# First layer of a three-layer graph network: which engine weights the gathered rows

## The chip, the cores and the metric

The kernel runs on one core of one Trainium2 chip. The metric is the device time of one execution in microseconds (us). Three runs of the kernel before took 2169.46, 2162.60 and 2162.24 us; their median, 2162.6 us, is the time that the change is measured against. The profiled execution is one more run; it took 2169.49 us, with a span of 2167.7 us from its first to its last instruction.

## The reference

A graph of 3125 nodes with 256 features and 53125 edges, sorted by their destination, passes through three attention layers: two of the first network (4 heads of 64 columns, then 1 head of 256) and one of the second (8 heads of 32, with edge features). The first layer is what matters here:

```
xW      = (x @ W).reshape(n, heads, out_ch)
alpha_s = sum(xW * a_src, -1);  alpha_d = sum(xW * a_dst, -1)
e = leaky_relu(alpha_s[src] + alpha_d[dst], 0.2)
m = segment_max(e, dst);  w = exp(e - m[dst])
z = segment_sum(w, dst)
out = segment_sum(xW[src] * (w / z[dst])[:, :, None], dst)
```

For each edge the row of its source is fetched, multiplied by one weight per head, and added up over the edges of a destination. The product of row and weight is the operation that the change deals out anew. The sums are divided by z afterwards, per node, so the row is multiplied by w alone.

## The kernel before

The 53125 edges are cut into 440 slots of 128 edges, each slot with destinations in one block of 128 nodes. Eleven slots make a batch (`B = 11`), and 40 batches a layer. The batches of a layer are worked on in a software pipeline, and three sets of buffers go round (`RING = 3`). In a text on a batch t the next ones are n1, n2 and n3.

What is done for each batch, by engine:

- POOL (GpSimd) issues 11 indirect DMAs (L1170), each of which fetches the 128 rows of a slot from the table of projected rows into `rows`. The gather of n3 into a buffer waits until the sums have been taken from what lay there (L1168, in three pieces: after slots 4, 8 and 11 of t).
- DVE (VectorE) builds the transposed one-hot of a batch (L661), adds source and destination scores (`scores`, L671 to L683), takes running maxima along the edges (`tops`, L696 to L707; `links`, L717 to L726; `finish_tops`, L733 to L741), masks (L749), multiplies its share of the rows (`mul`, L769, one instruction per slot for all four heads), adds each slot's sum to its block (`add`, L780), and rescales a block that goes on from one batch to the next (L761).
- ACT (ScalarE) copies the turned one-hot and the turned scores out of PSUM (L1284, L1291), copies the ends of the runs (L1300 to L1311), takes the exponential (L1317), copies the weights (L1323, L1325), and multiplies its share of the rows (`mul`, L1332, one instruction per slot and head, so four per slot in this layer).
- PE (TensorE) sums a slot (`sum_slot`, L1576, a float32 matmul of one-hot and weighted rows, recorded as two), turns scores and weights (L1529, L1564, L1567), the one-hot (L1499), and spreads the destination scores (L1512).

Who multiplies which slot is told by one string per layer, a letter for each of the 11 slots:

```
OWNER = ("VAVVAVAVVVV", "VAAAAAAAAAA", "VVAVPAPPAPP")
LEAD = (2, 2, 2)
```

V is DVE, A is ACT and P is POOL. The order of each engine's instructions is written out by hand: every engine runs through steps s = 0 to 10 for a batch t, and the table `AT` says at which step the smaller work for n1 and n2 stands. At step s the row multiplication of slot s + 2 stands (`LEAD`), which for steps 9 and 10 is that of slots 0 and 1 of n1. Each engine takes its instructions strictly in that order and waits at a semaphore where an input is missing. For the first layer, ACT's steps are, in the order of the code:

```
if s == AT[l]["link"]: link(n1); rescale(n1)
if s == AT[l]["exp"]: expw(n1)
if s == AT[l]["weights"]: weights(n1)
if left > 2 and s == AT[l]["copy"]: scores(n2)
if s + LEAD[l] in OWN[l]["A"]: mul(t, s + LEAD[l])
```

`weights` and `copy` both stand at step 8 there. PE's slot 10 comes right behind its turning of n2's scores (`scoresT` at step 9), and the first thing of PE's next batch is a load of eleven registers (`load`, L1602), ahead of slot 0. DVE loads registers too (L808), between `finish_tops` and the add of slot 5.

Of the kernel before, what the change touches and what calls it, by code (L numbers as in the profile page):

```python
# [61 lines left out]
EARLY = (1, 1, 4)  # L62
HOTS = ((0, 6), (6, B))

OWNER = ("VAVVAVAVVVV", "VAAAAAAAAAA", "VVAVPAPPAPP")
OWN = tuple({e: tuple(s for s in range(B) if o[s] == e) for e in "VAP"} for o in OWNER)
LEAD = (2, 2, 2)
TROW = 8
# [41 lines left out]
def gat_kernel(nc, x, src, dst, edge_attr, w1, as1, ad1, b1, w2, as2, ad2, b2, w3, as3, ad3, edge_w, edge_b, b3, out):  # L110
    ctx = ExitStack()
    with ctx:
# [235 lines left out]
        def weighted(eng, l, k, s):  # L348

            e = OWNER[l][s]  # L350
            before = sum(K * len(OWN[i][e]) for i in range(l))
# [1352 lines left out]
```

How the kernel before makes its waits and increments, by code:

```python
        def need(eng, name, count):  # L309
            if isinstance(count, int) and count <= 0:
                return
            eng.wait_ge(ev[name], count + SEED)
# [1 line left out]
        def need_apart(eng, *waits):  # L315
            for w, c in waits:
                if isinstance(w, str):
                    need(eng, w, c)
                else:
                    eng.wait_ge(w, c)
                if not isinstance(c, int):
                    eng.sem_inc(s_passed[eng], 1)
# [18 lines left out]
        def table_written(eng, l):  # L343
            for u in range(TROW):
                eng.wait_ge(s_tab[l][u], 16 * len(range(u, BLOCKS, TROW)))
# [33 lines left out]
        @block.vector  # L380
# [8 lines left out]
            def ch(inst):  # L389
                step[0] += 1
                inst.then_inc(p_dve, 1)
                dve.wait_ge(p_dve, step[0])
                return step[0]
# [11 lines left out]
            def products(l):
                H = HEADS[l]
                dve.wait_ge(s_avec[l], 32)
                for i in range(2):
                    ch(v.tensor_tensor(wprod, wts[l][:, :, 0:D],
                                       avec[l][:, i, :].unsqueeze(1).to_broadcast([P, 2, D]), ALU.mult))
                    ch(v.tensor_reduce(wts[l][:, :, D + i * H:D + (i + 1) * H],
                                       wprod.rearrange("p c (h n) -> p c h n", h=H), AX.X, ALU.add))
            dve.wait_ge(s_dst, 48)
            ch(v.tensor_scalar(dst_allf, dst_all, FAR, None, ALU.subtract))
            dve.wait_ge(p_pool, 6)
            for i, e in enumerate((0, TILES - 1)):
```

## Time and profile before

| | busy us | share of the span |
|---|---|---|
| PE | 1638.9 | 76% |
| PE weight loads | 1018.9 | 47% |
| DVE | 1655.6 | 76% |
| POOL | 1546.4 | 71% |
| ACT | 1067.4 | 49% |

The span is 2167.7 us and the profiled execution's own time 2169.49 us. The first layer's batches run from about 95 to 672 us of the span, the second layer's from about 745 to 1320 us, the third's from about 1395 us to 2134 us. Shares of busy time are averages over stages that are limited by different things, so the stage of the change has to be looked at by itself. In a row of the timeline the first number is the start in us from the span's start, the second the us from the first start to the last end, "x8" the number of instructions merged, and the bracket the engine's idle time ahead of it with what ended it. L780 is line 780 of the kernel.

### The profile page before, as it was taken

The numbers are of one execution on the slowest core, as the hardware profiler recorded it, in microseconds if no ns is written. First come the engines' busy times: TensorE is split into PE (matmuls) and PEld (weight loads), VectorE is DVE, ScalarE is ACT, GpSimd is POOL, SyncE is SP. The second block draws the span as 40 slices with busy tenths as digits, with TensorE's granted clock in tenths as the row PEclk, the third lists the DMA queues.
The fourth block names the chain that finished last, engine by engine and source line by source line (L and its number), as shares of the span: only waits on it lengthen the run. The fifth ranks groups of instructions, "written<-read, shape, count | busy, mean of one in ns | idle before, by whom it ended". The sixth has DMA issues, their size and how long they took to land. (4 is left out here: it accounts for less than half of the span.)

```text
span 2167.7 us, 42131 instructions
## 1 busy us (share of the span) xinstructions
PE 1638.9 (76%) x9240; PEld 1018.9 (47%) x9240; DVE 1655.6 (76%) x4609; ACT 1067.4 (49%) x3670; POOL 1546.4 (71%) x1714
## 2 busy tenths in 40 slices
PE   6378787888876467777777775678888888888883
PEld 5244454445443344444444443345555555555551
DVE  5577787777879556666666667768999999999988
ACT  3134344344432345554554544446666666666655
POOL 3767777777764577777777765757888777777763
PEclk9578878888887778888887888769999999999986
DMA  6745445544551244454544452233444444444421
GB/s 196 175 144 139 138 140 140 141 135 138 144 165 42 79 128 135 135 135 136 137 135 135 135 167 61 72 102 111 134 134 128 123 126 127 129 127 130 135 68 59
DMA packets 131323, 274.32 MB, mean 127 GB/s; under 512 B 40390, under 2 KB 65969, under 8 KB 131062
## 3 DMA queue, kind: packets, MB, share of 16 engines
q0 software_dynamic: 64128, 181.33, 30.7%
q1 hardware_dynamic: 62259, 86.45, 13.6%
q10 hardware_dynamic: 4699, 3.86, 0.6%
q8 instruction: 92, 1.51, 0.3%
q14 instruction: 145, 1.18, 0.2%
HBM read 255.34 MB, written 17.20 MB: 126 GB/s over the span
## 5 line engine op out<-in xcount | busy, mean ns | idle before, releaser
L1170 POOL DMA_INDIRECT rows<-table,index_all x1320 | 1283.6, 972 | 477.8 <-issue 355.0
L1576 PE MATMUL bank<-rows,onehot 128*128 128x264 f32 (+1 forms) x2640 | 950.8, 470 | 162.1 <-ACT rows L1332 85.4
L780 DVE TENSOR_TENSOR sums<-sums,bank 128x264 f32 (+1 forms) x1320 | 550.4, 417 | 212.2 <-PE bank L1576 133.3
L1576 PEld LDWEIGHTS bank<-rows,onehot 128*128 128x128 f32 x2640 | 485.3, 218 | 359.0 <-ACT rows L1332 132.8
L1332 ACT ACTIVATE rows<-rows,wgt 128x33 f32<-128x33 f32 (+2 forms) x1840 | 511.3, 358 | 0.1
L1284 ACT CAST onehot<-bank 128x768 f32<-128x768 bf16 x240 | 177.5, 741 | 198.1 <-PE bank L1499 197.9
L1340 ACT ACTIVATE prod<-bank 128x512 f32<-128x512 f32 x240 | 134.3, 560 | 206.2 <-PE bank L1588 202.4
L769 DVE TENSOR_TENSOR rows<-rows,wgt 128x260 f32<-128x260 f32 (+2 forms) x480 | 201.9, 421 | 0.7 <-ACT wgt L1325 0.7
L1595 PE MATMUL bank<-late,onehotT 128*128 x1320 | 195.9, 285 | 0.1
L1291 ACT COPY scoreT<-bank 44x256 f32<-44x256 f32 (+2 forms) x120 | 39.5, 329 | 280.3 <-PE bank L1529 235.3
L789 DVE TENSOR_TENSOR prod<-prod,bank 128x512 f32<-128x512 f32 x240 | 151.9, 633 | 13.1 <-PE bank L1595 8.3
L1499 PE MATMUL bank<-identb,onehotT 128*128 128x128 bf16 x1320 | 144.1, 258 | 11.6 <-DVE onehotT L661 7.2
L798 DVE TENSOR_REDUCE dots<-prod 128x16 f32<-128x512 f32 x240 | 151.9, 633 | 0.5
L1595 PEld LDWEIGHTS bank<-late,onehotT 128*128 128x128 bf16 x1320 | 113.1, 100 | 63.2 <-issue 45.9
L1182 POOL TENSOR_TENSOR rows<-rows,wgt 128x264 f32<-128x264 f32 x200 | 122.0, 645 | 19.1 <-ACT wgt L1325 18.5
L1529 PE MATMUL bank<-ident,score 128*44 128x128 f32 (+1 forms) x160 | 37.2, 321 | 128.5 <-DVE score L683 128.5
L1499 PEld LDWEIGHTS bank<-identb,onehotT 128*128 128x128 bf16 x1320 | 108.7, 118 | 44.8 <-issue 25.2
L1317 ACT ACTIVATE expT<-expT 44x256 f32<-44x256 f32 (+2 forms) x120 | 45.7, 381 | 146.1 <-DVE expT L741 146.1
L1588 PE MATMUL bank<-edgew,late 30*128 30x256 bf16 x440 | 92.0, 282 | 9.2 <-DVE onehotT L661 8.5
L1512 PE MATMUL bank<-dtab,onehotT 128*128 x1320 | 85.3, 177 | 10.7 <-issue 10.5
L1482 PE MATMUL bank<-wts,rows 128*128 128x264 f32 (+2 forms) x300 | 91.7, 435 | 1.9 <-ACT rows L1231 1.9
L1512 PEld LDWEIGHTS bank<-dtab,onehotT 128*128 128x128 bf16 x1320 | 74.5, 97 | 35.3 <-issue 11.5
(202 smaller groups left out, 1806.1 us busy)
## 6 DMA issues: line engine op xcount, KB each, us to landing
locb<-loc_d SPq DMA_DIRECT2D x120, 352.0 KB, 3.7
rows<-table,index_all POOLq DMA_INDIRECT x1320
flags<-flags_d SPq DMA_DIRECT2D x520, 27.5 KB
table<-rows SPq DMA_DIRECT2D x25, 136.0 KB, 1.7
table<-rows SPq DMA_DIRECT2D x25, 134.0 KB, 3.6
late<-table SPq DMA_DIRECT2D x1, 3300.0 KB, 15.4
table<-rows SPq DMA_DIRECT2D x25, 129.5 KB, 2.1
late<-table SPq DMA_DIRECT2D x1, 3212.5 KB, 15.4
```

The costliest lines, as they stand in the source:

```text
L769: done(v.tensor_tensor(r, r, w.to_broadcast([P, H, n]), ALU.mult), "mulv")
L780: done(v.tensor_tensor(a, a, sum_bank(l, t, s)[:, 0:VV], ALU.add), "add")
L789: done(v.tensor_tensor(prod[:, i % 2, 0:w], prod[:, i % 2, 0:w], ps_hdst[i % 2][:, 0:w], ALU.mult), "prod")
L798: done(v.tensor_reduce(dots[:, t.u, :, lo:hi].rearrange("p h s -> p s h"), prod[:, i % 2, 0:(hi - lo) * D].rearrange("p (s h c) -> p s h c ...
L1170: g.indirect_dma_start(out=rows[:, t.u, s, 0:ROW[l]], out_offset=None, in_=table[l], in_offset=bass.IndirectOffsetOnAxis(ap=index_all[:, t ...
L1284: done(a.copy(onehot[:, t.u, lo:hi, :].rearrange("p s e -> p (s e)"), ps_hotb[l][g][:, 0:(hi - lo) * P]), "hotT")
L1332: i = a.activation(r, r, ACT.Copy, scale=wgt[:, t.u, h * B + s:h * B + s + 1])
L1340: done(a.activation(prod[:, i % 2, 0:w], ps_enc[:, 0:w], ACT.Relu), "enc")
L1499: r = m.transpose(ps_hotb[l][g][:, (s - lo) * P:(s - lo + 1) * P], onehotT[:, t.u, s * P:(s + 1) * P], identb[:, :])
L1512: r = m.matmul(ps_e[:, AD + s * 24:AD + (s + 1) * 24], onehotT[:, t.u, s * P:(s + 1) * P], dtab3[:, bass.ds(b, 1), :, :].rearrange("p a i ...
L1576: done(m.matmul(sum_bank(l, t, s)[:, 0:VV], onehot[:, t.u, s, :], rows[:, t.u, s, 0:VV], start=True, stop=True), "agg")
L1595: r = m.matmul(ps_hdst[i % 2][:, (s - lo) * D:(s - lo + 1) * D], onehotT[:, t.u, s * P:(s + 1) * P], hnode3[:, bass.ds(b, 1), j, :].rearra ...
```

## The change

The string of the first layer is another one. DVE had slots 0, 2, 3, 5, 7, 8, 9 and 10 and ACT 1, 4 and 6; now DVE has 0, 3, 6 and 9, and ACT 1, 2, 4, 5, 7, 8 and 10. The arithmetic is the same, and so is every other line.

```
-OWNER = ("VAVVAVAVVVV", "VAAAAAAAAAA", "VVAVPAPPAPP")
+OWNER = ("VAAVAAVAAVA", "VAAAAAAAAAA", "VVAVPAPPAPP")
```

ACT's order in the middle of the layer, kernel before, from the copy of n1's weights (L1325) and the copy of n2's scores (L1291) on; L1332 are the row multiplications, four per slot, L1284 the one-hot, L1300 the ends of the runs:

```order
L1325 COPY wgt<-bank 128x44
L1291 COPY scoreT<-bank 44x256
L1332 ACTIVATE rows<-rows,wgt 128x65 x8
L1284 CAST onehot<-bank 128x768
L1332 ACTIVATE rows<-rows,wgt 128x65 x4
L1284 CAST onehot<-bank 128x640
L1300 COPY linkrow<-runs 1x44
```

The same place in the changed kernel:

```order
L1325 COPY wgt<-bank 128x44
L1291 COPY scoreT<-bank 44x256
L1332 ACTIVATE rows<-rows,wgt 128x65 x20
L1284 CAST onehot<-bank 128x768
L1284 CAST onehot<-bank 128x640
L1300 COPY linkrow<-runs 1x44
L1301 COPY linkrow<-runs 1x4x10
L1308 ACTIVATE rise<-drop 1x4
L1311 ACTIVATE scale<-rise 1x4
L1332 ACTIVATE rows<-rows,wgt 128x65 x8
L1317 ACTIVATE expT<-expT 44x256
```

Behind the copy of the scores there now stand slot 10 of t and slots 1, 2, 4 and 5 of n1; slots 7 and 8 stand ahead of the exponential. Slot 10 of t, which DVE had, is the first of the twenty.

DVE's order between the masking of n1's exponentials (L749) and the last of n2's scores (L683), kernel before; L769 are row multiplications, L780 the add of a slot's sum:

```order
L749 TENSOR_TENSOR expT<-expT,flags 44x128
L769 TENSOR_TENSOR rows<-rows,wgt 128x4x65
L780 ISA
L780 TENSOR_TENSOR sums<-sums,bank 128x264
L769 TENSOR_TENSOR rows<-rows,wgt 128x4x65
L671 TENSOR_REDUCE adsum<-bank 128x88
L678 COPY score<-adsum 128x11x4
L679 TENSOR_TENSOR score<-rows,adsum 128x11x4
L683 SCALAR_TENSOR_TENSOR score<-score 128x44
```

The same place in the changed kernel:

```order
L749 TENSOR_TENSOR expT<-expT,flags 44x128
L780 ISA
L780 TENSOR_TENSOR sums<-sums,bank 128x264
L769 TENSOR_TENSOR rows<-rows,wgt 128x4x65
L671 TENSOR_REDUCE adsum<-bank 128x88
L678 COPY score<-adsum 128x11x4
L679 TENSOR_TENSOR score<-rows,adsum 128x11x4
L683 SCALAR_TENSOR_TENSOR score<-score 128x44
```

Slot 8's multiplication is gone from here; slot 9's has stayed.

DVE's order from the ends of the runs (L726) to the first step of `finish_tops` (L733), kernel before and then the changed one:

```order
L726 TENSOR_TENSOR drop<-runs 1x4
L769 TENSOR_TENSOR rows<-rows,wgt 128x4x65
L780 ISA
L780 TENSOR_TENSOR sums<-sums,bank 128x264
L661 TENSOR_SCALAR onehotT<-locb,pidx 128x1408
L780 ISA
L780 TENSOR_TENSOR sums<-sums,bank 128x264
L733 SCALAR_TENSOR_TENSOR seg<-flags,bank,top 44x128
```

```order
L726 TENSOR_TENSOR drop<-runs 1x4
L780 ISA
L780 TENSOR_TENSOR sums<-sums,bank 128x264
L769 TENSOR_TENSOR rows<-rows,wgt 128x4x65
L661 TENSOR_SCALAR onehotT<-locb,pidx 128x1408
L780 ISA
L780 TENSOR_TENSOR sums<-sums,bank 128x264
L733 SCALAR_TENSOR_TENSOR seg<-flags,bank,top 44x128
```

The multiplication of slot 5 ahead of the add of slot 3 is gone, and that of slot 6 stands behind this add.

## Rows read from the trace of the kernel before

**Rows 1.** Lines, POOL, 118 to 645 us, then 760 to 1270 us

```profile
L1170 POOL DMA_INDIRECT rows<-table,index_all x401 | 400.6, 999 | 122.2 <-issue 110.0 <-PE bank L1576 12.2
...
L1170 POOL DMA_INDIRECT rows<-table,index_all x406 | 386.7, 952 | 123.7 <-issue 110.6 <-PE bank L1576 13.1
```

**Rows 2.** Waits, 118 to 645 us: us in total, times, longest

```profile
POOL rows L1170 <- issue: 110.0, 361, 0.3
...
DVE score L678 <- DMA rows<-table,index_all: 30.8, 18, 3.3
```

**Rows 3.** Timeline, ACT: copies of the turned scores of batches 2 and 39

```profile
118.39 0.36 ACT L1291 COPY scoreT<-bank 44x256 f32<-44x256 f32 x1 [2.27 <-PE bank L1529]
...
645.03 0.36 ACT L1291 COPY scoreT<-bank 44x256 f32<-44x256 f32 x1 [2.06 <-PE bank L1529]
```

**Rows 4.** Timeline, one batch in the middle of the first layer

```profile
299.91 0.36 ACT L1291 COPY scoreT<-bank 44x256 f32<-44x256 f32 x1 [2.12 <-issue]
...
300.00 1.25 PE L1576 MATMUL bank<-rows,onehot 128*128 128x264 f32 x2
300.18 2.02 ACT L1332 ACTIVATE rows<-rows,wgt 128x65 f32<-128x65 f32 x8
...
301.48 2.10 PE L1576 MATMUL bank<-rows,onehot 128*128 128x264 f32 x4 [0.23 <-issue]
...
312.62 0.20 DVE L683 SCALAR_TENSOR_TENSOR score<-score 128x44 f32<-128x44 f32 x1
312.88 0.62 PE L1529 MATMUL bank<-ident,score 128*44 128x128 f32 x2
...
313.54 0.36 ACT L1291 COPY scoreT<-bank 44x256 f32<-44x256 f32 x1 [2.13 <-PE bank L1529]
...
313.72 1.25 PE L1576 MATMUL bank<-rows,onehot 128*128 128x264 f32 x2 [0.22 <-DVE rows L769]
```

**Rows 5.** Windows: us, busy (x) PE, PEld, DVE, ACT, POOL; clock, DMA share, GB/s

```profile
144.90:157.68 12.78, 9.98 (x58) 6.00 (x58) 11.14 (x37) 5.92 (x22) 9.74 (x11) 1.00 0.50 144
299.91:313.54 13.63, 12.52 (x58) 7.36 (x58) 11.08 (x36) 5.91 (x23) 10.28 (x12) 0.75 0.51 143
130.71:144.90 14.19, 12.36 (x58) 7.61 (x58) 11.16 (x37) 6.01 (x22) 10.84 (x12) 0.76 0.50 140
95.00:645.00 550.00, 440.83 (x2204) 265.49 (x2202) 422.92 (x1325) 224.75 (x832) 416.49 (x415) 0.82 0.52 145
```

**Rows 6.** Timeline, DVE multiplications and POOL gathers side by side

```profile
310.55 1.37 POOL L1170 DMA_INDIRECT rows<-table,index_all  x1 [0.31 <-issue]
310.69 0.41 DVE L769 TENSOR_TENSOR rows<-rows,wgt 128x260 f32<-128x260 f32 x1
...
312.23 0.95 POOL L1170 DMA_INDIRECT rows<-table,index_all  x1 [0.30 <-issue]
```

**Rows 7.** Timeline, second layer: a multiplication behind the copy of the scores

```profile
1007.73 0.36 ACT L1291 COPY scoreT<-bank 11x256 f32<-11x256 f32 x1 [1.32 <-PE bank L1529]
...
1008.00 1.71 ACT L1332 ACTIVATE rows<-rows,wgt 128x257 f32<-128x257 f32 x4
1008.56 1.14 PE L1576 MATMUL bank<-rows,onehot 128*128 128x258 f32 x4 [0.86 <-ACT rows L1332]
```

**Rows 8.** Timeline, the first layer's start

```profile
111.57 0.59 DVE L661 TENSOR_SCALAR onehotT<-locb,pidx 128x1408 bf16<-128x1408 bf16 x1 [9.37 <-DMA locb<-loc_d]
...
115.51 1.06 POOL L1170 DMA_INDIRECT rows<-table,index_all  x1 [7.17 <-PE bank L1576]
```

**Rows 9.** Timeline, the first layer's last batches

```profile
658.29 2.98 ACT L1332 ACTIVATE rows<-rows,wgt 128x65 f32<-128x65 f32 x12
...
671.67 0.42 DVE L780 TENSOR_TENSOR sums<-sums,bank 128x264 f32 x1
```

## The prediction, as it was put on record

> **What bounds the layer now.** I first asked the groups by line for POOL. Between 118 and 645 us it issues 401 gathers of 999 ns, with 122.2 us of idle ahead of them, nearly all put down to "issue", which is time in which it waited for nothing [rows 1]. That is (400.6 + 122.2) / 401 = 1.304 us a gather, and 11 of them make 14.34 us a batch. The view of waits says the same from both ends: POOL's idle time is at most 0.3 us at a time, and DVE's scores wait 30.8 us in 18 pieces for gathered rows to land [rows 2]. Then I took the pace of the layer: ACT copies the turned scores of batch 2 at 118.39 us and of batch 39 at 645.03 us [rows 3], so 37 batches take 526.64 us, 14.23 us each. POOL sets the pace.
>
> The other engines are close behind. They pass work round in a ring, once a batch: scores turned by PE, copied by ACT, PE's slot 10, PE's slot 0 of the next batch, its other slots and the small matmuls between them, DVE's ends of runs and finish of the maxima, the mask, the next scores. Without the wait for rows the ring takes 14.23 - 30.8 / 37 = 13.40 us on average. One batch without such a wait takes 13.63 us from copy to copy [rows 4], at a mean granted clock of 0.75, and another 12.78 us at the full 2.4 GHz, another 14.19 us at 0.76 [rows 5]. So the ring has about 0.8 us a batch to spare, no more, and the question is what the change adds to the ring.
>
> **What the change adds.** Per batch, four multiplications of about 0.42 us leave DVE, and sixteen ACT instructions come, eight of which take 2.02 us [rows 4], so about 4 us. ACT is busy for 5.9 of 13.6 us of a batch [rows 5], so as a sum this fits. What counts is where the new work stands. Slot 10's multiplication comes behind the copy of n2's scores on ACT. Before, PE's slot 10 began 0.09 us after the copy's start (299.91, 300.00), in the next batch 0.18 us after it (313.54, 313.72), and the second time it was DVE's multiplication that it waited for. Now the copy comes first, multiplications begin 0.27 us after its start (299.91, 300.18), and four take 1.01 us: slot 10 can begin 1.28 us after the copy. That is 1.10 to 1.19 us later [rows 4]. Nothing of this is hidden: PE's only work behind the turned scores is slot 10, and slot 0 follows slot 10 by 1.48 us (300.00, 301.48), in which PE loads its registers. Slot 0 and all that follows move back with it. The second layer, where ACT has ten of eleven slots, shows the same place: PE waits 0.86 us for ACT's multiplication behind the copy [rows 7].
>
> What the ring gets back is small. From the ends of the runs to the scores DVE has one multiplication fewer, 0.41 us; the one of slot 6 now stands behind the add of slot 3, which waits for PE, so I count 0.1 us of it. ACT's other new work is early enough: the twenty instructions behind the copy take 0.27 + 5 us and end before PE has turned the one-hot, and slots 7 and 8 stand in the time in which ACT waits for DVE. So the ring gets 1.05 us longer, with 0.7 (all of the 0.41 counts) and 1.2 (none) as bounds.
>
> 13.40 + 1.05 = 14.45 and 13.63 + 1.05 = 14.68 us; I take 14.6, nearer to the second because a longer idle of PE in each batch speaks for the lower clock that this batch had. The ring is then above what POOL needs, POOL no longer counts, and (14.6 - 14.23) x 37 = 13.7 us are lost. The bounds of the ring: at the full clock 12.78 plus at most 1.2 is 13.98 us, at which POOL sets the pace again (a gain, below); at the lower clock of the third batch 14.19 + 1.05 = 15.24 us, 37 us lost.
>
> **Start and end.** At the start DVE's queue is held until 111.57 us by a DMA, with slot 7's multiplication behind it, and POOL's gather at 115.51 us has waited 7.17 us for slot 7's sum [rows 8]. ACT would have slot 7 ready earlier, and this wait goes. What is late next is the third piece of the same gather: it needs slot 10's sum, which comes 1.28 + 1.25 us after the copy at 118.39 us, at 120.9; POOL got there at about 115.51 + 4 x 1.30 = 120.7 us before. I count nothing. In the last batches, from 658.29 to 671.67 us, there are no gathers and DVE is without a gap, with ten multiplications in this time of which five go; 5 x 0.42 = 2.1 us is the most, nothing the least, and ACT's eight slots of 1.01 us end at 666.4 us, ahead of DVE [rows 9]. I take 2 us. The other layers stay as they are.
>
> Sum: 13.7 - 2 = 11.7 us. Of the profiled execution's 2169.5 us that makes 2181.2; that run lies 6.9 us above the median of the three, and from the median 2162.6 the forecast is **2174 us**. A difference of under 0.5%, 10.8 us, is what I take for no change.
>
> **Rivals.** *A: POOL goes on setting the pace, and gets faster.* A gather takes 0.95 us where nothing is in its way, but one of 1.37 us is seen beside a DVE multiplication: that one ends at 311.10 us and the gather 0.82 us later [rows 6]. In the second layer, where DVE multiplies one slot of eleven, the mean gather takes 952 ns, 47 ns less [rows 1], 0.52 us a batch. With four multiplications instead of eight about half of that goes: 0.26 x 37 = 9.6 us, and 2 us at the end, 2151 us. The Trainium skill (SBUF — State Buffer, section "SBUF: two separate sides") says that a VectorE instruction with two SBUF inputs and a GpSimd instruction that reads SBUF shut each other out for the whole instruction; the trace agrees by the stretched gather. By that rule alone the change would come out faster. For it speaks that the second layer has the same wait behind the copy and still runs with POOL unhindered; against it, that its multiplication there is one instruction instead of four and its DVE work lighter. It needs a ring of at most 14.0 us, which only the full clock gives.
>
> *B: the clock makes it worse.* Over the layer the granted clock is 0.82, a mixture of 1.2 and 2.4 GHz, and the same ring took 12.78 us at the full clock and 13.63 or 14.19 with part of it at half [rows 5]. The new idle time, over 1 us between the turned scores and slot 10, stands next to the register load, so PE does little there in every batch, not only in those that wait for rows. If each batch then has its slots 0 to 4 at 1.2 GHz, the ring is about 15.0 us: 28.5 lost, 2 back, 2189 us. The Trainium skill (TensorE: Matmul & The Clock Gate, part 1) has the gate throttled by default and released by activity; the rows agree in that the batches without a wait are the ones at 1.0. Against it: the waits for rows, which are idle time of PE too, go.
>
> *C: a draw.* If the ring is 14.3 us, what it costs is what the end gives back: 2163 us. This is the lower part of the forecast's own case rather than a mechanism of its own.
>
> **Chances.** The ring sets the pace at 14.3 to 14.9 us: 0.55, of which 0.33 lie more than 10.8 us above the median and 0.22 within. A: 0.25, half of it a gain of over 10.8 us. B: 0.20, nearly all beyond 10.8. Together faster 0.13, the same 0.37, slower 0.50. The range is 2151 to 2190 us: its low end is A with half of the stalls gone, its high end B; the forecast's own case alone spans 2163 to 2185.
>
> **What would show it.** If I am right, PE's slot sums (L1576) wait for ACT's multiplications (L1332) by about 1 us in each batch, some 40 us in all, where now they wait for DVE's; DVE's wait for gathered rows is near zero; POOL waits for PE's sums by more than 0.3 us in many batches; copy to copy is 14.6 us. If DVE still waits for rows and POOL never waits, A holds, and the mean gather falls towards 975 ns. If copy to copy is 15 us with the clock in the layer under 0.78, B holds. I am wrong in the main step if slot 10 does not begin over 1 us after the copy, or if slot 0 catches up what slot 10 lost.

## The result, and the profile after

The changed kernel takes 2197.88 us (median of 8 runs, 2196.1 to 2203.2) against 2163.68 us of the kernel before on the same chip: a ratio of 1.016, 95% interval 1.0145 to 1.0176, or 34.2 us more. The forecast was 2174 us, with 2151 to 2190 as range. Slower was right; the size was three times too small, and the time lies outside the range. The profiled execution took 2198.44 us, its span 2196.6 us. One kernel below was measured twice (e5 and e8), and five of its 21 runs took 2197.73 to 2202.61 us; the ratios leave them out.

| | before, us | after, us |
|---|---|---|
| PE busy | 1638.9 | 1653.4 |
| DVE busy | 1655.6 | 1621.2 |
| ACT busy | 1067.4 | 1222.9 |
| POOL busy | 1546.4 | 1543.7 |

DVE lost 34 us of work and ACT took on 155, and neither number says anything of the 34 us by which the kernel got slower. The pace of the layer does. From the timeline of the changed kernel, ACT's copies of the turned scores of batches 2 and 39, and PE's and DVE's rows of one batch in the middle (start, us, engine, what, the idle time ahead):

```profile
118.55 0.37 ACT L1291 COPY scoreT<-bank 44x256 f32<-44x256 f32 x1 [2.19 <-PE bank L1529]
...
301.83 0.37 ACT L1291 COPY scoreT<-bank 44x256 f32<-44x256 f32 x1 [2.05 <-PE bank L1529]
302.10 4.90 ACT L1332 ACTIVATE rows<-rows,wgt 128x65 f32<-128x65 f32 x20
303.22 1.25 PE L1576 MATMUL bank<-rows,onehot 128*128 128x264 f32 x2 [1.42 <-ACT rows L1332]
304.71 2.10 PE L1576 MATMUL bank<-rows,onehot 128*128 128x264 f32 x4 [0.24 <-issue]
...
310.69 0.43 DVE L780 TENSOR_TENSOR sums<-sums,bank 128x264 f32 x1 [1.14 <-PE bank L1576]
311.03 0.42 DVE L769 TENSOR_TENSOR rows<-rows,wgt 128x260 f32<-128x260 f32 x1
311.37 0.58 DVE L661 TENSOR_SCALAR onehotT<-locb,pidx 128x1408 bf16<-128x1408 bf16 x1
...
317.63 0.37 ACT L1291 COPY scoreT<-bank 44x256 f32<-44x256 f32 x1 [1.80 <-PE bank L1529]
...
683.79 0.37 ACT L1291 COPY scoreT<-bank 44x256 f32<-44x256 f32 x1 [1.65 <-PE bank L1529]
```

From 118.55 to 683.79 us are 565.24 us for 37 batches, 15.28 us each; before it was 526.64, or 14.23 [rows 3]. That is 38.6 us in the middle of the layer. The start moved by 0.16 us, and from the copy of batch 39 to the end of the layer's last add the changed kernel needs 26.48 us where the kernel before needed 27.06. All that follows this layer took 9.3 us less in this profiled execution than in that of before, on the same code; the latter lay 6.9 us above the median first shown, so the medians, not the two spans, are what to compare.

In the batch shown, slot 10 (303.22) begins 1.39 us behind the copy (301.83), where it began 0.09 us behind it before [rows 4]; PE waited 1.42 us for ACT. Slot 0 (304.71) follows after 1.49 us. From there to the next copy (317.63) pass 12.92 us. Over 36 batches of the trace the means are 1.39, 1.48 and 12.46 us.

The view of waits of the changed kernel, 118 to 684 us (us in total, times, longest):

```profile
DVE sums L780 <- PE bank L1576: 142.7, 180, 1.4
POOL rows L1170 <- issue: 109.2, 358, 0.3
PEld bank L1576 <- ACT rows L1332: 68.5, 37, 1.9
...
POOL rows L1170 <- PE bank L1576: 59.0, 41, 6.8
PE bank L1576 <- ACT rows L1332: 52.7, 37, 1.4
```

The same view of the kernel before, 118 to 645 us, for POOL's wait for PE's sums:

```profile
POOL rows L1170 <- PE bank L1576: 12.2, 40, 0.3
```

POOL waited for PE's sums about as often before, but never over 0.3 us and 12.2 us in all; now it is 59.0 us, with up to 6.8 us at a time. DVE's wait for gathered rows, 30.8 us before, is gone from the list; and PE waits for ACT's multiplication once in each of 37 batches. So the ring sets the pace and POOL no longer does. The groups by line (118 to 684 us) of the changed kernel, then the windows (us, busy by engine, then the granted clock, DMA share, GB/s): from 118 to 640 us the kernel before, and the changed kernel, and one batch of the changed kernel. The granted clock is a share of TensorE's full 2.4 GHz; at any one moment it is 1.0 or 0.5 in these traces, and a stretch has the mean.

```profile
L1170 POOL DMA_INDIRECT rows<-table,index_all x399 | 394.2, 988 | 168.2 <-issue 109.2 <-PE bank L1576 59.0
```

```profile
118.00:640.00 522.00, 424.36 (x2125) 255.55 (x2124) 409.12 (x1282) 219.01 (x811) 400.03 (x401) 0.83 0.52 145
118.00:640.00 522.00, 416.24 (x1975) 259.23 (x1973) 355.93 (x1056) 334.88 (x1294) 368.01 (x372) 0.75 0.46 130
301.83:317.63 15.80, 12.69 (x58) 7.88 (x58) 10.29 (x31) 9.84 (x39) 10.70 (x12) 0.75 0.45 125
```

A gather takes 988 ns, 11 less than before [rows 1], which no longer counts. The granted clock is 0.75 from 118 to 640 us, where it was 0.83 before (0.82 from 95 to 645 [rows 5]).

### The profile page after: what moved, and what is told of

Same layout as the page of the kernel before. It is cut to its first block and busy times, and to the rows that moved or that the text cites. A ratio compares the mean times of both kernels' runs of the same rounds, so it can differ in the third digit from the quotient of the medians.

```text
span 2196.6 us, 42611 instructions
## 1 busy us (share of the span) xinstructions
PE 1653.4 (75%) x9240; PEld 1041.9 (47%) x9240; DVE 1621.2 (74%) x4449; ACT 1222.9 (56%) x4310; POOL 1543.7 (70%) x1714
## 5 line engine op out<-in xcount | busy, mean ns | idle before, releaser
L1576 PE MATMUL bank<-rows,onehot 128*128 128x264 f32 (+1 forms) x2640 | 970.9, 481 | 182.9 <-ACT rows L1332 138.6
L780 DVE TENSOR_TENSOR sums<-sums,bank 128x264 f32 (+1 forms) x1320 | 553.4, 419 | 303.9 <-PE bank L1576 223.3
L1576 PEld LDWEIGHTS bank<-rows,onehot 128*128 128x128 f32 x2640 | 505.4, 225 | 370.4 <-ACT rows L1332 202.0
L1332 ACT ACTIVATE rows<-rows,wgt 128x65 f32<-128x65 f32 (+2 forms) x2480 | 664.1, 352 | 0.1
L1284 ACT CAST onehot<-bank 128x768 f32<-128x768 bf16 x240 | 178.0, 744 | 173.5 <-PE bank L1499 173.1
L1291 ACT COPY scoreT<-bank 44x256 f32<-44x256 f32 (+2 forms) x120 | 39.6, 330 | 251.6 <-PE bank L1529 174.2
L789 DVE TENSOR_TENSOR prod<-prod,bank 128x512 f32<-128x512 f32 x240 | 151.8, 633 | 11.4 <-PE bank L1595 6.0
L1499 PE MATMUL bank<-identb,onehotT 128*128 128x128 bf16 x1320 | 149.0, 264 | 12.2 <-DVE onehotT L661 7.4
L769 DVE TENSOR_TENSOR rows<-rows,wgt 128x260 f32<-128x260 f32 (+2 forms) x320 | 135.6, 424 | 0.7 <-ACT wgt L1325 0.6
```

The source lines that it names most:

```text
L769: done(v.tensor_tensor(r, r, w.to_broadcast([P, H, n]), ALU.mult), "mulv")
L780: done(v.tensor_tensor(a, a, sum_bank(l, t, s)[:, 0:VV], ALU.add), "add")
L789: done(v.tensor_tensor(prod[:, i % 2, 0:w], prod[:, i % 2, 0:w], ps_hdst[i % 2][:, 0:w], ALU.mult), "prod")
L1284: done(a.copy(onehot[:, t.u, lo:hi, :].rearrange("p s e -> p (s e)"), ps_hotb[l][g][:, 0:(hi - lo) * P]), "hotT")
L1332: i = a.activation(r, r, ACT.Copy, scale=wgt[:, t.u, h * B + s:h * B + s + 1])
L1499: r = m.transpose(ps_hotb[l][g][:, (s - lo) * P:(s - lo + 1) * P], onehotT[:, t.u, s * P:(s + 1) * P], identb[:, :])
```

## The experiments

All kernels but e2 and e9 start from the changed one. The pace is that of the copies of batches 2 and 39; "copy to 10" is from the copy to PE's slot 10, "10 to 0" from there to slot 0, "0 to copy" from slot 0 to the next copy: means over 36 batches of each trace, in us; the first or the last of 37 is left out, so that the three miss the pace by some 0.05 us. "Rows" is DVE's wait for gathered rows from 118 to 640 us, per batch, which is inside the last stretch. The clock is the granted one from 118 to 640 us.

| kernel | median us | ratio to before, 95% | pace | copy to 10 | 10 to 0 | 0 to copy | rows | clock |
|---|---|---|---|---|---|---|---|---|
| before | 2163.7 to 2166.7 | | 14.23 | 0.29 | 1.47 | 12.51 | 0.8 | 0.83 |
| after | 2197.88 | 1.0145 to 1.0176 | 15.28 | 1.39 | 1.48 | 12.46 | 0 | 0.75 |
| e1_slot10_back | 2157.61 | 0.9944 to 0.9979 | 13.98 | 0.26 | 1.47 | 12.28 | 0.4 | 0.81 |
| e2_slot10_alone | 2177.94 | 1.0039 to 1.0082 | 14.49 | 1.39 | 1.48 | 11.64 | 0.1 | 0.82 |
| e3_copy_later | 2156.58 | 0.9933 to 0.9974 | 14.08 | -0.23 | 1.24 | 13.13 | 1.1 | 0.82 |
| e4_load_mid | 2165.09 | 0.9978 to 1.0023 | 14.22 | 1.39 | 0.74 | 12.11 | 0 | 0.82 |
| e6_five_for_six | 2179.35 | 1.0048 to 1.0097 | 14.65 | 1.39 | 1.48 | 11.81 | 0 | 0.80 |
| e7_both | 2188.32 | 1.0081 to 1.0137 | 14.85 | 1.39 | 0.86 | 12.63 | 0 | 0.77 |
| e8_busy_again | 2162.76 | 0.9969 to 1.0003 | 14.17 | 1.63 | 1.53 | 10.97 | 0.2 | 0.94 |
| e9_before_busy | 2195.75 | 1.0100 to 1.0163 | 15.01 | 2.05 | 1.67 | 11.30 | 0 | 0.82 |
| e10_five_copy_later | 2157.82 | 0.9958 to 0.9990 | 14.05 | -0.22 | 1.28 | 13.03 | 1.2 | 0.84 |

### e1: slot 10 goes back to DVE

```
-OWNER = ("VAAVAAVAAVA", ...
+OWNER = ("VAAVAAVAAVV", ...
```

> The changed kernel with slot 10 alone given back to DVE (DVE 0 3 6 9 10, ACT 1 2 4 5 7 8). Theory 'one place': what the change costs is slot 10's multiplication behind the copy of the scores on ACT, 2.87 us from the copy to PE's slot 0 instead of 1.6, and the lower clock that this idle time brings. Then the ring falls below POOL's pace, copy to copy is 13.9 to 14.2 us, DVE waits for gathered rows again, and the time is 2150 to 2160 us. Rival 'ACT as a whole': ACT's six slots, the long run ahead of the one-hot casts and the two slots ahead of the exponential, make the ring longer; then copy to copy stays at 14.8 to 15.3 us and the time above 2185 us.

Measured: 2157.61 us, 40.3 us under the changed kernel and 0.4% under the kernel before. The view of waits of e1, 118 to 640 us, has DVE's wait for gathered rows again, and the groups by line have a faster gather:

```profile
DVE score L678 <- DMA rows<-table,index_all: 13.7, 16, 2.9
...
L1170 POOL DMA_INDIRECT rows<-table,index_all x399 | 389.7, 977 | 126.6 <-issue 110.0 <-PE bank L1576 16.7
```

The other five moves (slots 2, 5, 7 and 8 to ACT, slot 6 to DVE) cost no time so long as slot 10 is not behind the copy. They are not without effect: without the wait for rows e1's ring is 13.98 - 13.7 / 37 = 13.61 us, 0.2 more than the 13.40 of the kernel before, but POOL's pace hides it. With DVE multiplying five slots instead of eight a gather takes 977 ns instead of 999, and the layer runs at 13.98 us a batch. Slot 10 is a necessary part of the loss. This run doesn't tell whether it is sufficient.

### e2: slot 10 alone, in the kernel before

```
-OWNER = ("VAVVAVAVVVV", ...
+OWNER = ("VAVVAVAVVVA", ...
```

> The kernel before with slot 10 alone given to ACT (DVE 0 2 3 5 7 8 9, ACT 1 4 6 10). Theory 'one place': nearly the whole loss is there: copy to copy 14.9 to 15.5 us, PE waits for ACT's multiplications over 1 us a batch, 2185 to 2205 us. Rival 'ACT as a whole': ACT has four slots of eleven only, copy to copy stays under 14.4 us and the time within 5 us of the kernel before (2164 us).

Measured: 2177.94 us against 2165.39, 12.5 us more; less than expected. In the timeline of e2 the copies of batches 2 and 39:

```profile
119.83 0.37 ACT L1291 COPY scoreT<-bank 44x256 f32<-44x256 f32 x1 [2.27 <-PE bank L1529]
...
655.91 0.37 ACT L1291 COPY scoreT<-bank 44x256 f32<-44x256 f32 x1 [1.80 <-PE bank L1529]
```

(655.91 - 119.83) / 37 is 14.49 us a batch, with slot 10 again 1.39 us behind the copy, a stretch from slot 0 to the copy of 11.64 us and a clock of 0.82. Slot 10's move alone costs what it adds to the ring beyond the 0.8 us that the ring had to spare. Putting it back (e1) gave 40.3 us, putting it in by itself cost 12.5: the other moves cost no time alone, while POOL sets the pace, and a good deal together with slot 10, when nothing is to spare any more. The next runs look for that part, which sits in the stretch from slot 0 to the copy (12.46 against 11.64 us).

### e3: the copy of the scores stands behind slot 10's multiplication

```
-         link=5, exp=7, weights=8, hotT=(3, 4), copy=8,
+         link=5, exp=7, weights=8, hotT=(3, 4), copy=9,
```

> The changed kernel with the copy of the scores one step later on ACT (copy=9 instead of 8), so that slot 10's multiplication stands ahead of it; ACT still has seven slots. Theory 'one place': slot 10 is ready while PE still works on slots 8 and 9, the ring is short again, POOL sets the pace at 13.9 to 14.1 us a batch with its mean gather at about 975 ns, and the time is 2148 to 2158 us, below the kernel before. Rival 'ACT as a whole': same ACT work, so copy to copy stays near 15 us and the time above 2185 us.

Measured: 2156.58 us, 0.46% under the kernel before. One number in the table of steps, with the change's whole string kept, takes 41.3 us off. Slot 10 now begins 0.23 us before the copy does. The waits of e3, 118 to 640 us:

```profile
DVE score L678 <- DMA rows<-table,index_all: 41.7, 29, 3.6
...
POOL rows L1170 <- issue: 113.6, 373, 0.3
POOL rows L1170 <- PE bank L1576: 12.3, 26, 4.6
```

POOL sets the pace again, and the ring waits for it 41.7 us in all. So the twenty ACT instructions behind the copy are harmless as a mass; the place of four of them is what counts.

### e4: PE's register load moves from ahead of slot 0 to behind slot 5

```
-                    if left > 3 and l < 2:
+                    if left > 3 and l == 1:
...
+                            if l == 0 and left > 3 and s == 5:
+                                load(n3)
```

> The changed kernel with PE's register load of the first layer moved from ahead of slot 0 to behind slot 5. Theory: the 1.48 us from slot 10's start to slot 0's are this load, and it is part of the ring; slot 0 then follows slot 10 by 0.5 to 0.9 us, copy to copy falls from 15.3 to 14.5 us or less, and the time to 2165 to 2178 us. Rival: slot 0 waits there for something else (its bank, its weights); then the distance stays 1.48 us and the time 2198 us.

Measured: 2165.09 us, no different from the kernel before. In e4's timeline slots 10, 0 and 1 now run as one group behind the wait for ACT, and the gap of the load turns up ahead of slot 6:

```profile
300.69 0.68 PE L1576 MATMUL bank<-rows,onehot 128*128 128x264 f32 x2 [0.65 <-DVE sums L780]
...
307.62 3.01 PE L1576 MATMUL bank<-rows,onehot 128*128 128x264 f32 x6 [1.42 <-ACT rows L1332]
```

From slot 10 to slot 0 it takes 0.74 us instead of 1.48: the load costs 0.74 us. (The profile names DVE's add as what ended the gap ahead of slot 6, but PE's slot 6 now begins 1.31 us behind slot 5 on average, where it was 0.55 in the changed kernel.) The ring got 1.06 us shorter, though, and the other 0.35 us came in the stretch from slot 0 to the copy, to which the load was even added; the clock went from 0.75 to 0.82. That was the reason to look at the clock by itself.

### e5 and e8: ten small matmuls a batch while PE would stand idle

Seven behind the turning of the scores, three behind slot 10, into a PSUM bank that nothing reads.

```
                             scoresT(n2)
+                            if l == 0:
+                                for _ in range(7):
+                                    m.matmul(bank[7][:, 0:64], ident[:, :], ident[:, 0:64], start=True, stop=True)
...
                         sum_slot(t, s)
+                        if l == 0 and left > 2 and s == B - 1:
+                            for _ in range(3):
+                                m.matmul(bank[7][:, 0:64], ident[:, :], ident[:, 0:64], start=True, stop=True)
```

> The changed kernel with ten more small matmuls per batch on PE in the first layer, whose results nobody reads: seven between the turned scores and slot 10, where PE idles 1.4 us, and three between slot 10 and the register load. They add no work to the ring as long as they fit into the idle time. Theory 'clock': the idle time there brings half clock into the first slots of each batch; with PE kept at work the clock over the layer rises from 0.75 to 0.85 or more, slot 0 to copy falls from 12.46 to 11.5 us or less, and the time to 2155 to 2180 us. Rival 'order on DVE': the 12.46 us stand in DVE's order whatever the clock, and the time stays at 2195 us or above, more where the added matmuls push slot 0 back.

Measured: 2163.96 us (11 runs), 0.9959 to 1.0004 of the kernel before. The profiled execution of e5 took 2202.61 us, so its trace can't be set beside the others; e8 is the same kernel once more.

> The changed kernel with ten small float32 matmuls a batch on PE in the first layer (64 columns, into a PSUM bank that nothing reads): seven behind the turning of the scores, in the time in which PE waits for ACT's multiplication of slot 10, and three behind slot 10, in the time of the register load. It is the kernel of e5_busy_pe once more, since the profile of that run can't be set beside the others. Clock theory (about 0.5 us a batch of the changed kernel's loss comes from slots 0 to 4 at half clock): 2158 to 2170 us; slot 10 still begins 1.3 us or more behind the copy, slot 0 about 1.5 us behind slot 10, but from slot 0 to the next copy it takes 11.4 to 11.8 us instead of 12.46, at a granted clock of over 0.8 for the layer instead of 0.75. Rival (the clock is a bystander, and the matmuls helped in another way): slot 0 to copy stays at 12.3 us or more, and the gain is in the way from the copy to slot 0.

Measured: 2162.76 us (10 runs). The time is as expected; from slot 0 to the copy it is 10.97 us, less than the 11.4 to 11.8 expected, and the clock is 0.94. Timeline of e8, one batch, PE and the copies, then its windows row:

```profile
368.67 0.36 ACT L1291 COPY scoreT<-bank 44x256 f32<-44x256 f32 x1 [1.65 <-PE bank L1529]
...
370.05 0.71 PE L1576 MATMUL bank<-rows,onehot 128*128 128x264 f32 x2
...
371.57 1.13 PE L1576 MATMUL bank<-rows,onehot 128*128 128x264 f32 x4 [0.19 <-DVE sums L780]
...
382.06 0.37 ACT L1291 COPY scoreT<-bank 44x256 f32<-44x256 f32 x1 [1.79 <-PE bank L1529]
```

```profile
118.00:640.00 522.00, 452.77 (x2878) 335.39 (x2877) 378.75 (x1140) 356.03 (x1401) 394.06 (x400) 0.94 0.51 145
```

In this batch slot 10 begins as late as ever (370.05, 1.38 us behind the copy), slot 0 1.52 us after that. But slots 0 and 1 (371.57) take 1.13 us where the changed kernel's took 2.10 (304.71), and the next copy comes 10.49 us after slot 0. The way from the copy to slot 0 is on average 0.29 us longer than in the changed kernel, so the rival (that the matmuls help in another way) falls: the whole gain, 1.49 us a batch, lies behind slot 0, in work of which nothing was taken away. 1.44 us of it are there when DVE begins the add of slot 3 (3.73 us behind slot 0 instead of 5.17): from the start of slot 0 to the end of slot 3 PE takes 3.26 us instead of 5.00.

That is what the half clock costs in this stretch, and not what the change made it cost: in the kernel before the same slots already take 4.53 us.

By the Trainium skill (TensorE: Matmul & The Clock Gate, Part 1) the array's clock is throttled by default and activity releases it. e8 agrees, with 0.94 instead of 0.75 granted for the same work and ten matmuls more. In e9, below, the mean stayed at 0.82 with the same ten matmuls, though slots 0 to 3 took 3.94 us there instead of 4.53.

### e9: the same ten matmuls in the kernel before

> The kernel before with the same ten small matmuls. There slot 10 begins 0.1 to 0.2 us behind the copy, so the seven can delay it a little. Clock theory: what the matmuls give back in the changed kernel is what its clock lost; in the kernel before, where POOL's gathers set the pace at 14.34 us per eleven, a shorter ring only makes DVE's wait for gathered rows longer: 2155 to 2170 us, and the wait for rows rises from 31 us. Rival (the matmuls are worth about 35 us in any kernel of this kind): about 2130 us.

Measured: 2195.75 us against 2165.22, 30.5 us more. Neither expectation held. Timeline of e9, one batch:

```profile
311.77 3.09 PE L1623 MATMUL bank<-ident 128*128 128x64 f32 x14
312.02 0.36 ACT L1291 COPY scoreT<-bank 44x256 f32<-44x256 f32 x1 [2.03 <-PE bank L1529]
...
314.66 1.19 PE L1576 MATMUL bank<-rows,onehot 128*128 128x264 f32 x2
```

Here DVE has slot 10 ready at the copy, so PE has no wait to fill: slot 10 stands behind the seven matmuls (recorded as 14), which took 3.09 us in this batch, and begins 2.64 us after the copy; on average 2.05 instead of 0.29. The clock stayed at 0.82. I had allowed for "a little" delay and had not worked it out. As a control it does say two things: the matmuls are not worth 35 us in any kernel of this kind, and with 1.76 us more from the copy to slot 10, and 0.20 more from there to slot 0, the kernel before is slower by 30.5 us: a delay at the same place as the change's.

### e6: slot 5 stays with DVE instead of slot 6

```
-OWNER = ("VAAVAAVAAVA", ...
+OWNER = ("VAAVAVAAAVA", ...
```

> The changed kernel with DVE's slot 6 exchanged for slot 5 (DVE 0 3 5 9, ACT 1 2 4 6 7 8 10); both engines keep their counts and slot 10 stays on ACT. Theory 'order on DVE': from PE's slot 0 to the copy the changed kernel takes 12.46 us and the kernel with slot 10 alone on ACT 11.64, because slot 6's multiplication stands behind the add of slot 3, for which DVE waits, while slot 5's stood ahead of it in that wait; then slot 0 to copy falls by 0.4 to 0.7 us, copy to copy to 14.6 to 14.9 us, and the time to 2174 to 2186 us. Rival 'clock alone': the 0.8 us are the lower clock (0.75 against 0.82 over the layer); then nothing moves, 15.2 us and 2198 us.

Measured: 2179.35 us, 18.5 us under the changed kernel, as expected. DVE multiplies as many rows as in the changed kernel. Its timeline in e6, around the add of slot 3:

```profile
303.26 0.41 DVE L769 TENSOR_TENSOR rows<-rows,wgt 128x260 f32<-128x260 f32 x1
304.35 0.43 DVE L780 TENSOR_TENSOR sums<-sums,bank 128x264 f32 x1 [0.69 <-PE bank L1576]
304.70 0.58 DVE L661 TENSOR_SCALAR onehotT<-locb,pidx 128x1408 bf16<-128x1408 bf16 x1
```

The same place in the kernel before, where DVE has slot 5 too:

```profile
306.28 0.41 DVE L769 TENSOR_TENSOR rows<-rows,wgt 128x260 f32<-128x260 f32 x1
306.62 0.41 DVE L780 TENSOR_TENSOR sums<-sums,bank 128x264 f32 x1
306.96 0.57 DVE L661 TENSOR_SCALAR onehotT<-locb,pidx 128x1408 bf16<-128x1408 bf16 x1
```

The add of slot 3 waits for PE. Slot 5's multiplication stands ahead of it and fits into that wait; slot 6's stands behind it (311.03 in the changed kernel), and everything behind it, the end of the maxima, the mask, the next scores, is later: from the add to the building of the one-hot it is 0.68 us there and 0.35 us here. Per batch e6 takes 0.63 us less. About half of that is this difference. The clock is also higher (0.80 against 0.75), but not in the first slots: PE's slots 0 to 3 take 4.99 us in e6 and 5.00 in the changed kernel. 0.26 us stand at the end, between the start of DVE's scores (L671) and the copy (1.60 us against 1.86), where PE's turning of the scores takes 0.44 us instead of 0.57. ACT, which has slot 6 in place of slot 5, begins its first cast of the one-hot (L1284) at nearly the same place in both, 2.72 and 2.77 us behind slot 0, so its side of the exchange is not the cause.

### e7: e6 and e4 together

> The changed kernel with both: DVE 0 3 5 9 (slot 5 for slot 6) and PE's register load moved from ahead of slot 0 to behind slot 5. Slot 10 is still behind the copy on ACT. If the ring is a sum of these terms, 15.28 - 1.06 (what the load gave by itself) - 0.4 to 0.7 is 13.5 to 13.8 us, below POOL's pace; DVE waits for rows again, copy to copy is 13.9 to 14.1 us and the time 2150 to 2160 us, below the kernel before. If the two are the same time counted twice, it stays at 14.2 us and 2165 us.

Measured: 2188.32 us, 23 us above e4: a miss. The waits of DVE from 118 to 640 us, first e4's line, then e7's, and e7's timeline of one batch:

```profile
DVE adsum L671 <- ACT wgt L1325: 7.5, 24, 0.6
```

```profile
DVE adsum L671 <- ACT wgt L1325: 32.4, 34, 1.7
```

```profile
309.12 0.28 DVE L749 TENSOR_TENSOR expT<-expT,flags 44x128 f32<-44x128 f32 x1
309.15 1.22 PE L1576 MATMUL bank<-rows,onehot 128*128 128x264 f32 x2
...
310.30 0.33 PE L1564 MATMUL bank<-ident,expT 44*128 44x44 f32 x1
...
310.77 0.23 ACT L1323 COPY rows<-bank 128x44 f32<-128x44 f32 x1 [2.72 <-PE bank L1567]
...
311.19 0.43 DVE L671 TENSOR_REDUCE adsum<-bank 128x88 f32<-128x264 f32 x1 [1.01 <-ACT wgt L1325]
```

With the load behind slot 5, the mask (309.12) is done before PE has ended slot 7 (309.15 to 310.37), and the weights are turned only then (310.30); DVE's scores wait for them, 1.01 us here. So PE is now the late part of this stretch, and the time that slot 5's place saves on DVE only makes DVE wait longer. Moreover PE's slots 7, 8 and 9 take 0.93, 1.11 and 1.01 us on average in e7 and 0.71, 0.87 and 0.80 in e4: more of the half clock fell there, on PE's part of the ring. Why it fell there stays open.

### e10: e6 and e3 together

> The changed kernel with slot 5 on DVE in place of slot 6 (as e6_five_for_six) and the copy of the scores behind slot 10's multiplication on ACT (as e3_copy_later, which alone gave 2156.6 us with 42 us of waits for rows). Theory (both terms of the ring's lengthening are gone, and POOL sets the pace): 2152 to 2160 us, with DVE's wait for rows above 42 us, no faster than e3 by more than 4 us, since a gather goes on taking about 0.985 us and 0.3 us behind the one before. Rival (as in e7_both the place of slot 5 brings nothing once PE's own chain is the later one): 2160 us or more, with PE's slots 7 to 9 later than in e3.

Measured: 2157.82 us, the waits for rows 44.1 us from 118 to 640 us, 2.4 more than in e3. No faster than e3: where POOL sets the pace a shorter ring is only a longer wait.

## Why the prediction was wrong in size

**What bounds the layer.** It held. The ring had 0.8 us a batch to spare, and whatever put more on it (after, e2, e4, e6, e7, e9) ended POOL's lead, while what kept slot 10 out of the copy's way (e1, e3, e10) left it.

**Slot 10 behind the copy.** It held: 1.28 us was worked out from the copy's start to slot 10, 1.39 measured, and slot 0 follows 1.48 us later, as read from [rows 4]. e2 has this term by itself, with nothing given back: 13.40 + 1.10 to 1.19 is a ring of 14.50 to 14.59 us, measured 14.49, for 12.5 us in all.

**"What the ring gets back is small."** This is the step that failed, in size and in sign. Taken together the four slots that DVE loses besides slot 10, with slot 6 that it takes, were to give back 0.1 us a batch; instead the ring of the changed kernel is 15.28 - 14.49 = 0.79 us longer than e2's. In the terms of the sum, 1.05 us was forecast on a ring of 13.40 and 1.88 measured, 1.1 of it slot 10's and 0.8 from the term that was to give 0.1 back. From slot 0 to the copy the forecast had 14.6 - 1.28 - 1.48 = 11.84 us, and it is 12.46, against 11.64 in e2.

The traces of e2 and of the changed kernel show where these 0.82 us stand (means over the same 36 batches):

| stretch | e2, us | after, us |
|---|---|---|
| PE's slot 0 to DVE's add of slot 3 | 4.89 | 5.17 |
| that add to the one-hot (L661) | 0.34 | 0.68 |
| the one-hot to the mask (L749) | 3.55 | 3.68 |
| the mask to the scores (L671) | 1.23 | 1.07 |
| the scores to the copy (L1291) | 1.63 | 1.86 |

The second row is slot 6: I saw that its multiplication stands behind the add of slot 3, which waits for PE, and counted only how much of the 0.41 us of relief that eats. But slot 5's multiplication, which went, had stood in that wait: with it (e2) the add still waits 0.11 us, without it (changed kernel) 0.48 us. Its going gave nothing, and slot 6's coming is all cost; the exchange in e6 takes 0.63 us a batch and 18.5 us less. The fourth row is what slot 8's going gave, 0.16 us. The first row, and half of what the last one adds, are PE at the lower clock: slots 0 to 3 take 5.00 us instead of 4.70 (granted 0.61 and 0.66 there), and turning the scores 0.57 instead of 0.45.

**The ring to add to.** I had 13.40 us as the mean ring and 13.63 as one batch at 0.75 of the clock, and took 14.6, nearer to the second. For slot 10 alone the mean was the right one (e2). For the whole change neither was, since both keep the clock of before: 0.83 there, 0.82 in e2, 0.80 in e6 and 0.75 in the changed kernel.

**The clock, rival B.** It had 0.20, and its mark was copy to copy of 15 us at a clock under 0.78: measured are 15.28 and 0.75. Its end was right and its reason only in part. It put the half clock down to PE's idle time ahead of slot 0; but e2 has the same 1.4 us of idle and a clock of 0.82, and the fall to 0.75 comes only with the other slots, slot 6 above all (e6, 0.80). Nor do the rows bear out that the batches without a wait are the ones at 1.0: two of the three in [rows 5] are at 0.75 and 0.76, and over the whole trace of before the 19 batches without a wait for rows have a mean clock of 0.80, one of them 1.00, and the 18 with one of over 0.5 us have 0.86. So half clock in slots 0 to 4 was no new state that the change could bring: slots 0 to 3 took 4.53 us before, and take 5.00 now and 3.26 in e8. That it is dear is shown by e8, with 1.49 us of the stretch behind slot 0; of this the change itself made 0.3 us in slots 0 to 3 against e2, 0.5 against the kernel before. Slot 6's place costs as much at the higher clock (0.69 us from the add of slot 3 to the one-hot in e8). Which comes first in the changed kernel, the longer wait or the lower clock, the runs don't tell.

**Rival A.** It was right about POOL, and only slot 10 kept it from coming true: with slot 10 out of the way the mean gather is 977 and 987 ns, and the kernels take 2157.61 and 2156.58 us, where A said 2151. The rule that it leaned on, of the Trainium skill (SBUF — State Buffer, section "SBUF: two separate sides"), gives the direction. The traces agree with that only roughly: in the kernel before gathers beside a DVE multiplication take 1012 ns on average and the others 964, but with DVE multiplying seven slots instead of eight, in e2, the mean gather is 1016 ns and not shorter than 999, and with four slots it is 989 in the changed kernel and 968 in e4.

**Start and end.** The start was counted at nothing and moved by 0.16 us. The end was to give 2 us and gave 0.6. The mask of the last batch and the last add of the layer, first the mask in the kernel before (its last add stands at 671.67 [rows 9]), then both in the changed kernel:

```profile
657.26 0.28 DVE L749 TENSOR_TENSOR expT<-expT,flags 44x128 f32<-44x128 f32 x1
```

```profile
697.00 0.28 DVE L749 TENSOR_TENSOR expT<-expT,flags 44x128 f32<-44x128 f32 x1
...
709.85 0.42 DVE L780 TENSOR_TENSOR sums<-sums,bank 128x264 f32 x1
```

From the mask to the last add it takes 12.85 us instead of 14.41, so 1.6 of the 2 us came, with DVE again almost without a gap. But from the copy of batch 39 to this mask it takes 13.21 us instead of 12.23 (683.79 and 645.03 to the masks): slot 10 stands behind this last copy too. I had counted 37 batches of the longer ring, and the end needed a part of one more.

**The range.** Its upper end, 2190 us, was B alone. The trace of before held a batch of 14.19 us at 0.76 of the clock, from which I had worked out a ring of 15.24 us and "37 us lost" in the bounds; with nothing back at the end that is 2200 us. I wrote this bound down and then left it out of the range.

The best versions are the changed string with the copy one step later (e3, 2156.58 us), the same with slot 10 on DVE (e1, 2157.61) and e10 (2157.82); their intervals overlap. Each is 0.3 to 0.5% faster than the kernel before.

## What to carry to other kernels

Where engines pass work round in a ring, the busy time of the engine that takes work over says little: ask behind which instruction in its queue the new work stands, and which wait the old work had been filling, since work that fills a wait is free to keep and gives nothing when it goes. A delay in such a ring can lower TensorE's granted clock and be paid for twice (0.81 in e1, 0.75 with slot 10 moved as well), though it need not (0.83 before, 0.82 in e2), so the range of a forecast that adds idle time there should reach to the slowest period seen at the half clock. A step one place later in a table of steps was worth as much here as the choice of engine (e3 41.3 us, e1 40.3).

## What the runs showed that I had not expected

- PE's wait of 1.4 us a batch ahead of slot 10 is the same in e2, e6 and the changed kernel, and the granted clock over the layer is 0.82, 0.80 and 0.75. What beside that wait sets it isn't settled.
- Matmuls whose results nobody reads took 35 us off the median of one kernel (e8 against after) and added 30.5 to another (e9), by whether PE was waiting where they stand.
- The load of eleven registers on PE is worth 0.74 us between two slots (e4), and PE can do it behind slot 5 as well as long as DVE is the later one there: in e4 it was, in e7 it was not.
